# Attention and expert layers on one core: low-rank sum over the mixed product, delta products amid the down products, operands moved in SBUF

### What does this kernel compute?

```python
for e in range(NUM_EXPERTS):
    c = jnp.sum(jnp.where(sf == e, wf, 0.0), axis=1)
    lo_up = LORA_ALPHA * (xt @ up_A[e].T @ up_B[e].T)
    lo_gate = LORA_ALPHA * (xt @ gate_A[e].T @ gate_B[e].T)
    h_e = jax.nn.silu(base_up + lo_up) * (base_gate + lo_gate)
    ch = c[:, None] * h_e
    mixed_h = mixed_h + ch
    lora_down = lora_down + LORA_ALPHA * (ch @ down_A[e].T @ down_B[e].T)
out = mixed_h @ w_down.T + lora_down
```

### What was edited?

The split of the second scaled product is left out. The second low-rank sum runs over the split of `mixed`, so it holds both products' sums, and the masks make up for it: the second sum times the second mask, less the first sum times the difference of the masks. `mask_delta` gets two buffers. The delta product stands between the two halves of the down products, in the second chunk behind the fold and ahead of all of them. The shifts of the value operand, the down matrix and the low-rank result within the 512-byte line change.

```diff
-APART_X, APART_V, APART_Q, APART_O, APART_DOWN, APART_Y = 320, 128, 192, 64, 224, 96
+APART_X, APART_V, APART_Q, APART_O, APART_DOWN, APART_Y = 320, 448, 192, 64, 64, 448
...
-        mask_delta = local("mask_delta", [P, GT2])
-        parts = local("parts", [P, 2, 3, 2, GT2], F32R)
+        mask_delta = local("mask_delta", [P, 2, GT2])
+        parts = local("parts", [P, 2, 2, 2, GT2], F32R)
...
                 def sum_y(n):
                     pool.wait_ge(y_read, 2 * n + 2)
-                    pool.tensor_tensor(y_masked[:, 0, :], y_masked[:, 0, :], y_masked[:, 1, :], ALU.add).then_inc(y_summed, 1)
+                    pool.tensor_tensor(y_masked[:, 0, :], y_masked[:, 1, :], y_masked[:, 0, :], ALU.subtract).then_inc(y_summed, 1)
...
-                        pe.wait_ge(part_lo, 3 * u + k + 1)
+                        pe.wait_ge(part_lo, 2 * u + k + 1)
...
-                def down(n, j):
+                def down(n, j, begin=0, end=TT2):
...
-                    pe.wait_ge(part_lo, 3 * u + 3)
-                    for t in range(TT2):
+                    pe.wait_ge(part_lo, 2 * u + 2)
+                    for t in range(begin, end):
...
                             down_low_rank(*before)
-                            if j == 1:
-
-                                delta(n, p, j)
-                                if not first:
-                                    fold(n - 1)
-                            down(*before)
+                            if j == 1 and not first:
+                                fold(n - 1)
+                            ahead = 0 if j == 1 else HALF
+                            if ahead:
+                                down(*before, 0, ahead)
+                            delta(n, p, j)
+                            down(*before, ahead, TT2)
...
-                        if j != 1:
+                        if j == 0 and first:
                             delta(n, p, j)
...
                     act.activation(mask_rows[:, p, 0, :], banks[0][:, :], ACT.Copy).then_inc(mask_copied, 1)
-                    need(act, z_masked, 4 * n)
-                    need(act, second_ready, n)
-                    act.activation(mask_delta[:, :], banks[1][:, :], ACT.Copy).then_inc(mask_copied, 1)
+                    act.activation(mask_delta[:, p, :], banks[1][:, :], ACT.Copy).then_inc(mask_copied, 1)
...
                     if k == 0:
                         act.wait_ge(base_done, u + 1)
-                        need(act, mix_done, u)
-                        need(act, part_lo, 3 * u - 2)
+                        need(act, part_lo, 2 * u - 1)
                     else:
                         act.wait_ge(delta_done, u + 1)
-                        need(act, part_lo, 3 * u - 1)
+                    need(act, mix_done, u)
...
-                    act.activation(parts[rows, j % 2, k, HI, :], gated[rows, k, :] if k < 2 else mixed_sb[rows, 0, :],
+                    act.activation(parts[rows, j % 2, k, HI, :], (gated, mixed_sb)[k][rows, 0, :],
                                    ACT.Copy).then_inc(part_hi, 1)
...
                         part_hi_of(n, j, 1)
-                        part_hi_of(n, j, 2)
...
-                        dve.tensor_tensor(y_masked[:, k, :], yb[k][:, :], mask_rows[:, p, k, :], ALU.mult).then_inc(y_read, 1)
+                        m = mask_delta[:, p, :] if k == 0 else mask_rows[:, p, 1, :]
+                        dve.tensor_tensor(y_masked[:, k, :], yb[k][:, :], m, ALU.mult).then_inc(y_read, 1)
...
                         mix(n, j)
                         part_lo_of(n, j, 1)
-                        part_lo_of(n, j, 2)
```

More of the change, by code:

```diff
@@ L1110, in second_mask @@
                     need(pool, y_read, 2 * n - 2)
-                    pool.tensor_tensor(mask_rows[:, p, 1, :], mask_rows[:, p, 0, :], mask_delta[:, :],
+                    pool.tensor_tensor(mask_rows[:, p, 1, :], mask_rows[:, p, 0, :], mask_delta[:, p, :],
                                        ALU.add).then_inc(second_ready, 1)
@@ L1228, in down_low_rank @@
                             last.then_inc(y_done, 1)
-                def down(n, j):
+                def down(n, j, begin=0, end=TT2):
                     u = HC * n + j
-                    if j == 0:
+                    if j == 0 and begin == 0:
                         need(pe, out_read, TT2 * n - HALF)
@@ L1243, in down @@
                         last = down_product(pe, ob[t // 2][:, (t % 2) * D:(t % 2 + 1) * D],
-                                            lambda a, c: parts[:, j % 2, 2, a, t * P:(t + 1) * P],
+                                            lambda a, c: parts[:, j % 2, 1, a, t * P:(t + 1) * P],
                                             lambda a, c: down_sb[:, a, j, :], j, weights_first=False,
                                             start=(j == 0 and t % 2 == 0), stop=False)
-                    last.then_inc(down_done, 1)
+                    if end == TT2:
+                        last.then_inc(down_done, 1)
                 def fold(n):
@@ L1334, in part_hi_of @@
                     u = HC * n + j
-                    if k < 2:
-                        act.wait_ge(scale_done, 2 * u + k + 1)
+                    if k == 0:
+                        act.wait_ge(scale_done, 2 * u + 1)
                     else:
@@ L1402, in mask_z @@
                     for which in range(2):
-                        m = mask_rows[:, p, 0, :] if which == 0 else mask_delta[:, :]
+                        m = mask_rows[:, p, 0, :] if which == 0 else mask_delta[:, p, :]
                         bank = pair[0][1] if k == 1 and isinstance(n, int) and n == 0 else z_bank
@@ L1432, in mix @@
                     dve.wait_ge(scale_done, 2 * u + 2)
-                    need(dve, part_hi, 3 * u)
-                    need(dve, part_lo, 3 * u)
+                    need(dve, part_hi, 2 * u)
+                    need(dve, part_lo, 2 * u)
                     rows = rows_of(j)
@@ L1439, in part_lo_of @@
                     u = HC * n + j
-                    dve.wait_ge(part_hi, 3 * u + k + 1)
+                    dve.wait_ge(part_hi, 2 * u + k + 1)
                     rows = rows_of(j)
-                    lo_part(lo_place(j, k), gated[rows, k, :] if k < 2 else mixed_sb[rows, 0, :],
+                    lo_part(lo_place(j, k), (gated, mixed_sb)[k][rows, 0, :],
                             parts[rows, j % 2, k, HI, :]).then_inc(part_lo, 1)
@@ L1571, in _ @@
                 dve.wait_ge(y_read, 2 * NG2)
-                dve.tensor_tensor(y_masked[:, 0, :], y_masked[:, 0, :], y_masked[:, 1, :], ALU.add).then_inc(y_summed, 1)
+                dve.tensor_tensor(y_masked[:, 0, :], y_masked[:, 1, :], y_masked[:, 0, :], ALU.subtract).then_inc(y_summed, 1)
                 y_lo_of(NG2 - 1)
```

### Where does the old version spend its time?

The page is one execution under the profiler, slowest core; times in us unless marked ns, Lnnn a source line. Parts: engine busy times, 40 slices in busy tenths (PEclk is TensorE's granted clock), DMA queues, the critical chain, the costliest instruction groups (busy, mean ns, idle before and its releaser), DMA issues. The chain is left out here.

```text
span 1217.6 us, 24617 instructions
## 1 busy us (share of the span) xinstructions
PE 1176.8 (97%) x8389; PEld 1095.4 (90%) x8389; DVE 892.7 (73%) x2638; ACT 665.2 (55%) x1857; POOL 86.3 (7%) x111
## 2 busy tenths in 40 slices
PE   6999999999999999999999998899999999999996
PEld 6999999999999999999999997688888888888874
DVE  5776676676676676676676886778878788888876
ACT  5765665665665665665665664444444444444432
POOL 3000000000000000000000000210121111010000
PEclk9999999999999999999999998799999999999997
DMA  4131101101101101101101002000101011010001
GB/s 170 40 124 36 34 0 34 34 0 34 34 0 34 34 0 34 34 0 34 34 0 35 26 10 66 22 18 18 36 18 36 21 31 51 17 35 18 18 18 35
DMA packets 35259, 38.89 MB, mean 32 GB/s; under 512 B 2064, under 2 KB 30864, under 8 KB 35216
## 3 DMA queue, kind: packets, MB, share of 16 engines
q1 hardware_dynamic: 35216, 38.35, 9.5%
HBM read 25.76 MB, written 12.58 MB: 31 GB/s over the span
## 5 line engine op out<-in xcount | busy, mean ns | idle before, releaser
L617 ACT ACTIVATE attn_prob<-attn_neg_s,attn_neg_max 128x128 f32<-128x128 f32 x512 | 198.7, 390 | 118.6 <-DVE attn_neg_max L762 118.6
L96 PE MATMUL bank<-x1t_in,split_area 128*128 128x256 f32 x1920 | 245.9, 284 | 9.2 <-DVE split_area L738 7.5
L96 PEld LDWEIGHTS bank<-x1t_in,split_area 128*128 128x128 f32 x1920 | 233.0, 190 | 9.8 <-issue 9.4
L96 PE MATMUL bank<-attn_wo_sb,attn_o_sb 128*128 128x256 f32 x1536 | 192.1, 282 | 0.0
L96 PEld LDWEIGHTS bank<-attn_wo_sb,attn_o_sb 128*128 128x128 f32 x1536 | 183.9, 190 | 0.1
L1341 ACT ACTIVATE ffn_parts<-raw 128x512 fp32r<-128x512 f32 (+1 forms) x144 | 91.2, 633 | 166.7 <-DVE raw L1427 162.1
L738 DVE TENSOR_TENSOR turned<-bank,turned 128x512 fp32r<-128x512 f32 x128 | 82.4, 686 | 98.3 <-ACT turned L603 98.2
L603 ACT ACTIVATE turned<-bank 128x512 fp32r<-128x512 f32 x128 | 69.8, 595 | 128.6 <-PE bank L494 128.5
L483 PE MATMUL bank<-attn_kt,attn_q_sb 128*128 128x128 f32 x1024 | 125.0, 275 | 0.7 <-ACT attn_q_sb L625 0.7
L483 PEld LDWEIGHTS bank<-attn_kt,attn_q_sb 128*128 128x128 f32 x1024 | 119.4, 192 | 1.0 <-ACT attn_q_sb L625 0.9
L1389 DVE TENSOR_TENSOR ffn_parts<-raw,ffn_parts 128x512 fp32r<-128x512 f32 (+1 forms) x144 | 100.4, 699 | 20.8 <-ACT ffn_parts L1341 19.2
(11 more groups left out here) (157 smaller groups left out, 1794.8 us busy)
## 6 DMA issues: line engine op xcount, KB each, us to landing
attn_xt_raw<-x_t SPq DMA_DIRECT2D x16, 256.0 KB, 2.7
attn_x_res<-x SPq DMA_DIRECT2D x16, 256.0 KB, 2.9
x_dram<-x_cur SPq DMA_DIRECT2D x16, 256.0 KB, 3.0
x1t_dram<-x1t_cur SPq DMA_DIRECT2D x16, 256.0 KB, 2.1
x1t_in<-x1t_dram SPq DMA_DIRECT2D x8, 512.0 KB, 3.6
ffn_x_res<-x_dram SPq DMA_DIRECT2D x8, 512.0 KB, 3.8
out<-ffn_summed SPq DMA_DIRECT2D x7, 512.0 KB, 3.1
raw<-wq SPq DMA_DIRECT2D x4, 512.0 KB, 8.4
```

The lines of the kernel that those rows point to most:

```text
L96: last = eng.matmul(out, stationary(a, c), moving(b, c), start=start and m == 0, stop=stop and m == n - 1, skip_group_check=True)
L617: last = act.activation(out, src, ACT.Exp, bias=neg_max[:, n:n + 1], scale=-1.0, accum_out=row_sum[:, n:n + 1])
```

### How long did it take before?

| | |
|---|---|
| time, median of 3 runs | 1216.32 us (1216.07 to 1216.94) |
| the profiled execution | 1219.35 us, span 1217.6 us |
| TensorE matmuls busy | 1176.8 us, 97% of the span, 8389 of them |
| DVE, ACT, POOL busy | 892.7 us (73%), 665.2 us (55%), 86.3 us (7%) |
| splitting of the chunks' products on ACT (L1341), x144 | 91.2 us, 633 ns each |
| splitting of the chunks' products on DVE (L1389), x144 | 100.4 us, 699 ns each |

### What was expected?

TensorE was taken to bound both halves, busy 599.83 of 600 us in attention and 57.90 of 60 in the expert half. Sum: 1216.3 - 5 (boundaries) - 3 (addresses) = 1208 us, range 1201 to 1215.

### What happened to the run time?

The kernel needs nearly the same time, 0.46% less.

The changed kernel takes 1210.86 us (median of 5 runs, 1209.43 to 1212.84) against 1216.32 us before: 0.9954 of the time, 95% interval 0.994 to 0.9968, or 5.5 us less. The profiled execution has a span of 1211.0 us after 1217.6 us.

The account below looks back on a forecast made before the run.

Parts of the forecast that it names:

- The boundary gives 0.7 us net for each of 7, 5 us in all: Expert half, group boundary: fold fills the second chunk's 0.90 us gate wait; 0.7 us net at 7 boundaries, 5 us.
- The addresses give 3 us: 768 value and some 600 down and fold products gain 3 ns each from new addresses: 4 us, taken as 3.
- Removed splits are off the path: Expert half: one ACT copy and one DVE subtraction fewer per hidden chunk, about 0.71 us of DVE, by itself gains nothing.
- The later low-rank operand costs something: Group boundary: the second low-rank sum waits for mix, copy and subtraction in series, about 0.7 us later.
- The delta amid the down products gives nothing: Expert half, chunks other than the second: earlier delta gains nothing, though the first chunk's may wait for its gate.

### Why was the prediction right in the total, and which of its steps were not?

The time fell because TensorE does the fold of the group before where it used to wait for the second chunk's gate; this place in each group is called the boundary here. With that move as the only change the kernel took 1208.5 us, 7.9 us less than its own reference of 1216.45, and TensorE's waits from 820 to 1120 us, at six boundaries, fell from 6.6 to 1.8 us. The whole new order alone gave 1206.1 us, 10.0 less than its own reference. The other two parts of the change took some of it back: with the second low-rank sum over the mixed product 1208.5 us, with the new addresses as well 1210.9 us. In sum -10.0 + 2.4 + 2.3 = -5.3 us, and 5.5 were measured. Of totals alone the last two steps would not be certain, since their intervals overlap; the stages show them at a granted clock of 1.00. From the second to the seventh turning of the masks, once in each group, it took 272.5 us before, 266.7 with the new order, 267.5 with the new sum on top and 268.2 with the addresses as well, and the addresses lost 1.6 us in 12 groups of attention besides.

1208 us was predicted, with a range that holds the result, but by two errors of opposite sign: order and sum gave 7.8 us where 5 had been counted, and the addresses cost 2.3 us where a gain of 3 had been counted. That the total came out within 3 us is in part luck.

- *The boundary gives 0.7 us net for each of 7, 5 us in all.* The cause was right, the size too small. The wait that was read is 0.90 us, but the down products behind the fold waited another 0.23 us, for DVE to read the output banks, and the blocks behind both waits ran 0.1 us longer each. A group went from 54.59 to 53.50 us with the fold moved alone, 1.1 us, and to 53.61 us with the whole order and the new sum. Seven times 1.09 us is 7.6 us.
- *The addresses give 3 us.* This step failed, with the wrong sign. The new addresses cost 2.3 us in the total of the changed kernel (put alone into the kernel before they changed its total by 0.1 us, as the hand-over from attention to the experts then took 5.3 us less), and in attention the stretch of 12 groups took 548.4 us with the old value address and 550.0 with the new one. The gain had been argued from one product that runs at 115 ns and lies 64 bytes from its partner. With the value 64 bytes away on the other side the stretch took 545.2 us, at no distance 551.0 us. Distance does not set the rate of the value products, and a block's time does not hang on its own operands' places alone: in the changed kernel the output block behind the value block went from 2.75 to 2.83 us although its operands stayed.
- *Removed splits are off the path.* Right in the total, too simple in the mechanism. A DVE pass and an ACT pass less per chunk, without the new order, gave no gain (ratio 1.0014, a group at 54.48 us after 54.59). But the delta's wait at six boundaries fell from 5.4 to 1.4 us, so the removed pass had been in its chain; the low-rank product's new wait of 2.4 us for the later split took this back. What leaving out the pass alone would give, no run shows.
- *The later low-rank operand costs something.* Right: at the boundary the weight loads wait 0.37 us for it, and a group takes 0.2 us longer (53.42 to 53.61). What was left out is the end of the kernel, where no next group hides it: from the last mask turn to the end it took 107.7 us with the order alone and 109.3 with the new sum on top.
- *The delta amid the down products gives nothing.* Right between groups (0.01 us a group with the new sum, 0.08 without) and with a wait for its gate, as feared, but in the first chunk alone and of 0.24 us. Wrong at the end, where it gave 1.7 us: in the last group the time goes by the chain through silu, gate and split, and with the earlier delta that chain starts 1.8 us earlier.

That the full engine was given work in its gap was worth 7.9 of the 10.0 us that the new order gave. Less work for an engine that is not full (DVE at 50 of 60 us), together with a later operand, was worth nothing. What sets the rates of the value and output blocks stays open; no run here tells it.

### What carries over to other kernels?

Where an engine that is full everywhere else waits at one place for a chain, look for work that is ready by then and put it there first: moving one block ahead of another gave 7.9 us without taking any work away, while taking work off the engines beside it, at the price of a later operand, gave nothing. Time the parts of a bundled change one by one, since two of the three here cost about 2 us each and the order alone, with a better address, ran at 1201.9 us. Choose an operand's address by measuring the blocks of its stage, and the ones behind it, at several places.

### What did the runs show of the hardware?

The place of the value operand in its 512-byte line changes the time of a stretch in which TensorE hardly ever waits (12 groups of attention, busy for at least 544.7 of 545 us): 545.2, 551.0, 548.4 and 550.0 us at shifts of 64, 0, 128 and 448 bytes, at a granted clock of 1.00. Two kernels with different expert halves gave 545.16 and 545.14 us at 64, so it is not chance of the execution. The Trainium skill says in "SBUF — State Buffer", section "SBUF: two separate sides", that on the engine side only the port pair shared by DVE and GpSimd causes contention, and in "TensorE: Matmul & The Clock Gate", Part 2, that loading the next weights does not take read bandwidth from the running matmul. Neither place names an operand's address as a cost; if they were all there is to it, an address would be worth nothing. The measurement decides: it was worth up to 5.8 us in 12 groups.

DVE and GpSimd get in each other's way just ahead of the boundary of the changed kernel, in the timeline:
```profile
938.25 1.29 POOL L1121 TENSOR_TENSOR raw<-raw 128x512 f32<-128x512 f32 x1 [17.11 <-DVE raw L1449]
...
938.80 1.29 DVE L1425 TENSOR_TENSOR raw<-raw 128x512 f32<-128x512 f32 x1
...
947.38 0.69 DVE L1425 TENSOR_TENSOR raw<-raw 128x512 f32<-128x512 f32 x1
```
The same DVE pass (128x512, both inputs in SBUF) takes 1.29 us while GpSimd adds the masked sums, and 0.69 us otherwise, and it ends 0.55 us after GpSimd does; so it is at each of the five boundaries from 820 to 1060 us. It stands in the chain through mix, copy and split that the low-rank product's weight loads wait 0.37 us for. The Trainium skill says of such a pair in "SBUF — State Buffer", section "SBUF: two separate sides", that whichever starts first holds the shared ports for its whole instruction and the other waits. The trace agrees to 0.14 us: 939.54 + 0.69 = 940.23 us, and the pass ended at 940.09.

The granted clock differs between executions of one kernel. In the profiled ones of the kernels here it lies below 1.00 at the hand-over from attention to the experts (0.80 to 0.94 from 740 to 800 us) and in the last 20 us; of the others only the mean is on record. 23 runs of the kernel before lie in groups by that mean: 1219.1 to 1219.6 us at 0.984 and 0.985, 1216.4 to 1217.6 at 0.986, 1214.5 to 1216.1 at 0.989. A change of 2 us can be seen in a total only with many runs, but plainly in the distance of two marks within a stage whose clock is 1.00.
